# Q and K weights of the fifth ring slot in memory of their own, loaded in passes 1 and 2

## The diff under test

The scratch for dynamic transfers is set to 1,024 bytes of each partition. Slot 4 becomes two tensors of 32 KB per partition, one for Q and K, which is allocated outside the graph stage's memory, and one for V and O, which stays where the slot was. The eight pieces of Q and K of group 4 are issued in chunks 4, 5, 7 and 8, in the passes 1 and 2 of the graph stage. Slot 4 now holds four experts in place of five, two in each half, so that slot 1 takes four in place of three. The total of the transfers is the same.

```diff
+        early = [(AREA_SLOT + 1, w, k) for w in (0, 1) for k in range(NC)]
...
                 if 3 <= q < 7:
                     load_piece(sp, a, late, *keys[2 * (q - 3) + part])
+                if q in (4, 5, 7, 8):
+                    load_piece(sp, a, late, *early[2 * (4, 5, 7, 8).index(q) + part])
...
     parts = late["ring"][r]
-    part, at = divmod(start, 4 * WM // len(parts))
+    part, at = divmod(start, parts[0].shape[1])
...
-PLACES = [(r, i, i * EW) for r in SLOTS_ORDER for i in range(PLACES_IN_SLOT)][:EXPERTS]
+HALF_PLACES = (0, EW, 2 * WM, 2 * WM + EW)
+PLACES = [(r, i, at) for r in SLOTS_ORDER
+          for i, at in enumerate(HALF_PLACES if r == AREA_SLOT + 1 else range(0, PLACES_IN_SLOT * EW, EW))][:EXPERTS]
...
         for n in range(AREA_SLOT + 1, GROUPS_A):
-            load_group(sp, a, late, n, range(4))
+            load_group(sp, a, late, n, range(2, 4) if n == AREA_SLOT + 1 else range(4))
...
-                [m.sb(f"ring{KEYS_SLOT}_{w}", [P, 2 * WM]) for w in ("qk", "vo")], [m.sb(f"ring{AREA_SLOT}", [P, 4 * WM])]],
+                [m.sb(f"ring{KEYS_SLOT}_{w}", [P, 2 * WM]) for w in ("qk", "vo")], [m.sb(f"ring{AREA_SLOT}", [P, 4 * WM])],
+                [m.sb(f"ring{AREA_SLOT + 1}_qk", [P, 2 * WM])]],
...
-        late["ring"] += [[m.sb(f"ring{r}", [P, 4 * WM])] for r in range(AREA_SLOT + 1, RING)]
+        late["ring"][AREA_SLOT + 1].append(m.sb(f"ring{AREA_SLOT + 1}_vo", [P, 2 * WM]))
...
-    nc = bacc.Bacc("TRN2", target_bir_lowering=False, num_devices=1)
+    nc = bacc.Bacc("TRN2", target_bir_lowering=False, num_devices=1, dynamic_dma_scratch_size=1024)
```

## The program it belongs to

```python
# per core: x is (2, 32, 512), ctx_4096 is (2, 16, 512)
x = x + graph_attention(ctx_4096, layernorm(x))      # two graph passes, conv, instance norm
# self-attention: 32 heads of 128, causal
h = layernorm(x)
q, k, v = h @ wq, h @ wkv[:, :4096], h @ wkv[:, 4096:8192]
x = x + softmax(q @ k.T * scale, causal) @ v @ wo
# experts: 2 shared and 16 routed, all of them computed and weighted by the gate
h = layernorm(x)
gate = top2(softmax(h @ router_w + router_b) + router_bias)
x = x + sum(gate[e] * ((silu(h @ w1[e] + b1[e]) * (h @ w2[e] + b2[e])) @ w3[e] + b3[e]))
```

## Where the time went without the edit

| what | us |
|---|---|
| median of 3 runs (lowest to highest) | 403.86 (403.42 to 404.18) |
| time of the profiled execution | 407.41 |
| span of its slowest core, core 2 | 405.6 |
| spans of the eight cores | 392.5 to 405.6 |
| PE busy on core 2 | 287.4 (71%) |
| DVE busy on core 2 | 242.5 (60%) |
| first matmul of the self-attention on core 2 | at 275.8 |
| last matmul group of the experts on core 2 | at 399.45, 1.94 long |

### Its profile

The page is one execution under the profiler, slowest core; times in us unless marked ns, Lnnn a source line. Parts: engine busy times, 40 slices in busy tenths (PEclk is TensorE's granted clock), DMA queues, the critical chain, the costliest instruction groups (busy, mean ns, idle before and its releaser), DMA issues.

```text
span 405.6 us, 14024 instructions; the slowest of 8 cores (392.5 to 405.6 us)
## 1 busy us (share of the span) xinstructions
PE 287.4 (71%) x5778; PEld 224.2 (55%) x5778; DVE 242.5 (60%) x852; ACT 130.2 (32%) x393; POOL 147.9 (36%) x292
## 2 busy tenths in 40 slices
PE   0022352465978897699979997528999998759775
PEld 0022352355867786589866887515567776335331
DVE  6997986699557688765883699461332253244101
ACT  0910401111535443655564666400211111121101
POOL 0662304374599554793477645222000000000000
PEclk9999956555997899898996999956999999869969
DMA  2377000533057610661038788939599999999960
GB/s 31 30 224 228 2 4 6 61 41 41 5 74 107 101 34 13 104 75 17 4 49 182 166 201 199 292 111 266 159 249 278 287 282 303 271 271 270 266 172 13
DMA packets 153349, 55.64 MB, mean 137 GB/s; under 512 B 103171, under 2 KB 138223, under 8 KB 153286
## 3 DMA queue, kind: packets, MB, share of 16 engines
q1 hardware_dynamic: 145574, 54.57, 55.5%
q10 hardware_dynamic: 7712, 0.19, 1.1%
HBM read 48.70 MB, written 0.26 MB: 121 GB/s over the span
## 4 chain that ended last, share of the span: by engine, by line
PE 31%; SPq 27%; DVE 13%; issue 7%; POOL 7%; DMA 4%; ACT 1%; POOLq 0%; DVEq 0%; ACTq 0%
SPq L1342 10%; SPq L1402 6%; SPq L1401 3%; SPq L1340 3%; PE ps_v L1072 3%; PE ps_acc L1072 3%; PE ps_t L966 2%; DVE ring L1118 2%; PE ps_t L983 2%; DVE ring L1105 2%; SPq L1360 2%; SPq L1400 2%; DMA ring<-L_ffn_ew 2%; PE ps_acc L1765 2%; POOL dif L667 2%
## 5 line engine op out<-in xcount | busy, mean ns | idle before, releaser
L796 POOL TENSOR_TENSOR pn<-e,oz 128x480 f32<-128x480 f32 x44 | 45.0, 1022 | 3.4
L783 POOL TENSOR_TENSOR e<-fs,mx 128x160 f32<-128x160 f32 x44 | 20.9, 474 | 47.5 <-DVE mx L1221 47.4
L1236 DVE STREAM_TRANSPOSE pt<-pn 128x512 f32<-128x512 f32 x44 | 30.8, 701 | 7.4 <-POOL pn L796 5.3
L868 ACT ACTIVATE e<-e 128x160 f32<-128x160 f32 x44 | 14.8, 336 | 60.9 <-POOL e L783 60.9
L1729 POOL MEMSET e_mhalf<- 64x1 f32 x1 | 0.1, 97 | 80.5 <-DVE x L1672 80.5
L1217 DVE TENSOR_REDUCE fs<-ps_qk 128x160 f32<-128x480 f32 x22 | 14.3, 651 | 19.7 <-PE ps_qk L1039 19.6
L1049 PE MATMUL ps_o<-wc,ring 128*128 128x32 f16 (+1 forms) x352 | 25.4, 190 | 0.5 <-issue 0.4
L1050 PE MATMUL ps_o<-wc,ring 128*128 128x32 f16 (+1 forms) x352 | 25.4, 190 | 0.0
L1050 PE MATMUL ps_pt<-wc,ring 128*128 128x32 f16 (+1 forms) x352 | 24.8, 189 | 0.3 <-issue 0.3
L1049 PE MATMUL ps_pt<-wc,ring 128*128 128x32 f16 (+1 forms) x352 | 24.7, 189 | 0.0
L1481 PE MATMUL ps_qk<-ring,a_hT 128*64 128x256 f32 x192 | 24.4, 410 | 0.5 <-ACT a_hT L1597 0.5
(11 more groups left out here) (377 smaller groups left out, 830.3 us busy)
## 6 DMA issues: line engine op xcount, KB each, us to landing
ring<-L_attn_wkv SPq DMA_DIRECT2D x48, 256.0 KB, 5.8
ring<-L_ffn_ew SPq DMA_DIRECT2D x48, 256.0 KB, 6.3
ring<-L_attn_wq SPq DMA_DIRECT2D x24, 256.0 KB, 4.8
ring<-L_attn_wo SPq DMA_DIRECT2D x24, 256.0 KB, 6.2
ring<-ring_vo SPq DMA_DIRECT2D x40, 64.0 KB, 2.5
ring<-dif SPq DMA_DIRECT2D x40, 64.0 KB, 3.5
ring_qk<-L_attn_wq SPq DMA_DIRECT2D x8, 256.0 KB, 5.3
ring_qk<-L_attn_wkv SPq DMA_DIRECT2D x8, 256.0 KB, 4.4
```

What stands on the lines that cost most here:

```text
L783: pool.tensor_tensor(e[:, x % 3, :, :], fs[:, x % 2, :, :], mx[:, x % 2, :].unsqueeze(2).to_broadcast([P, GB, K]), ALU.subtract).then_inc( ...
L796: pool.tensor_tensor(pn[:, x % 2, :, 0:PB * K].rearrange("p u (i k) -> p u i k", i=PB), e[:, x % 3, :, :].unsqueeze(2).to_broadcast([P, GB ...
L1236: dve.transpose(pt[:, x % 2, :], pn[:, x % 2, :, :].rearrange("p u c -> p (u c)")).then_inc(S["pt_ready"], 1)
```

## Measured

The kernel now needs 0.56% less time.

The changed kernel takes 403.33 us (median of 20 runs; lowest 399.99), the kernel before 404.74 us over 20 runs. The ratio is 0.9944, with a 95% interval from 0.9921 to 0.9967: about 2.3 us faster, where 4.3 were forecast (399.6 of 403.86, a ratio of 0.9895). The ratio is taken from undisturbed executions alone, so it is not the quotient of the two medians.

The account below looks back on a forecast made before the run. TensorE bounds the attention, the weight stream the experts, and the slowest core the time. Core 2's 405.6 us less core 0's 400.5 gives 5.1, less 0.8 for the graph stage; 403.86 less about 4.2 gives 399.6 us (396.8 to 403.2).

Parts of the forecast that it names:

- TensorE is the limit of the attention: Attention, 296 to 340 us: TensorE is busy 42.80 of 44 us, so earlier weights bring nothing there.
- The last weights land earlier, and the waits of TensorE for the experts' weights go: Experts: moving 2.1 MB into the graph stage lands the last experts about 7 us earlier, removing waits of 1.70 and 2.94 us.
- Waiting also costs clock: Experts, core 2: without the longer wait, its 3.68 us group saves another 1.7 us, and a slow group behind some 0.9.
- The slowest core sets the time: Whole program: core 2 falls from 405.6 to some 398.5 us, core 0 stays at 400.5, so the gain is 5.1 us.
- The cost in the graph stage: Graph stage: eight more issues in front of chunk transfers take back perhaps 0.8 us of the gain.
- The way to the other side: Passes 1 and 2: pieces delay awaited chunk transfers by 7 us, experts return 4.6: 406.2 us; slower by over 0.2%, chance 0.09.
- 399.6 us, at most 403.2: Whole kernel: forecast time 399.6 us, 396.8 to 403.2 in 8 of 10 cases.

## Looking back

### Why the gain was half of what was forecast

The main cause: the kernel gained in the experts what was expected, and the early loads took about half of it back in the graph stage, where 0.8 us had been allowed for them. With the same eight pieces issued ahead of the first chunk, at an idle time of the DMA engines, the kernel took 0.9867 and 0.9891 of the time before in two comparisons; as the change places them it took 0.9944, 0.9918 and 0.9952. Set against the changed kernel measured beside it, the placement is worth 0.5% and 0.6%, that is 2.1 to 2.5 us (95% intervals 0.3 to 4.1 and 1.0 to 4.0). What grew in the graph stage is TensorE's idle time at the borders between its blocks of 256 instructions, because the packet with the next block started later: 1.39 to 1.46 us behind the start of the block before with four early pieces in pass 1, 1.15 to 1.26 us without.

Point by point:

- *TensorE is the limit of the attention.* Right. The attention took 80.6 us in the mean of the cores before and 80.4 after.
- *The last weights land earlier, and the waits of TensorE for the experts' weights go.* Right. The last expert's weights landed at 380.7 us in the mean of the cores in place of 387.0, 6.3 us earlier where about 7 had been expected. The waits were 2.24 us in the mean of the cores (6.06 on the worst) and are zero on all eight; the experts went from 34.3 to 31.0 us. With the new memory layout but the pieces loaded late, the waits were there (3.1 us) and the time was 0.9974 (0.9943 to 1.0006) of before.
- *Waiting also costs clock: a group of 16 matmuls took 3.68 us behind the longest wait.* Right. Without the wait it takes 1.90 us, and the granted clock of the slowest core from 380 to 394 us rose from 0.76 to 1.00, which is 2.4 GHz throughout. On core 2 the experts went from 38.9 to 30.8 us, 8.1 us where the waits and the slow groups had been put at about 7. Of the 3.3 us of the mean core 2.24 us are waits; the rest was not traced group by group.
- *The slowest core sets the time, and a core without waits gains nothing, so the program gains about 5.1 us less the cost in the graph stage.* The 5.1 us held: with the pieces at the start the kernel gained 1.1 to 1.3%, 4.4 to 5.4 us. That it held so closely is partly luck, as it was the difference of two cores in a single execution.
- *The cost in the graph stage is perhaps 0.8 us, for eight more issues in front of chunk transfers.* This step failed. It had no row under it, and the place of the pieces moved the time by 2.1 to 2.5 us. Pass 1 took 48.1 to 48.6 us in the mean of the cores in six profiles without early pieces there, and 50.0 to 50.3 us in five with them: 1.8 us. Four in pass 2 cost at most some tenths; eight there cost about 1 us, so the kernel with all eight in pass 2 (0.9937 and 0.9936) was no better than the change that the intervals resolve. With all eight behind the last chunk transfer of pass 1, where none of them stands in front of a chunk transfer of that pass, the kernel still took 0.9952 of the time before, and pass 1 took 50.3 us. Loading the pieces twice, which keeps the cost and drops the gain, made 1.0043 (0.9998 to 1.0088), against 0.9974 with the same layout and the pieces loaded only late.
- *The way to the other side: the pieces delay the chunk transfers that TensorE waits for.* The direction was right and the mechanism wrong. TensorE has no wait for a chunk transfer from 112 to 158 us, in pass 1, in any profile, and the wait for the first chunk of pass 2 stayed at 3.1 to 3.4 us. Instead TensorE stands idle for longer at fixed places of its instruction stream, with no semaphore that it waits for: 4.0 to 4.9 us in pass 1 without early pieces, 5.3 to 5.8 with four, 6.4 with eight. That is 1.2 us of the 1.8 that four cost. The rest lies in its busy time, 41.2 to 42.0 us with four and 40.7 to 41.0 without, for about the same work; the granted clock of the pass was 0.80 to 0.84 against 0.83 to 0.86. No run separates the two. The idle time is on the way to pass 2: VectorE waited for TensorE 7.9 to 8.4 us in pass 1 with four pieces, 5.9 to 6.6 us without.
- *399.6 us, at most 403.2.* The measured 403.33 us is 3.7 us above the forecast and 0.1 us above the range. The cost in the graph stage is the main part of it. Another 0.9 us is the base: the time before was itself 404.74 us over 20 runs, not 403.86. The profiled execution of before, from which all terms were read, took longer than any of the three timed runs (407.41 against 404.18 us at most), and a difference of spans in it was taken off the median of the others.

What the idle time is can be read from the traces. TensorE stops at the borders of blocks of 256 of its instructions, and goes on 1.1 to 1.7 us after a packet of the instruction queue has landed: so it was in all 319 idle times of 0.15 us or more that no semaphore ended, from 112 to 158 us, in eleven profiles and on every core with complete records. One border falls behind the 25th of a run of 48 matmuls that no semaphore wait separates. The mean break there was 0.2 to 0.7 us without early pieces in pass 1 and 0.8 to 1.5 us with four. On one core of the changed kernel the packet for it started 3.58 us after TensorE had begun the block before, took 1.00 us, and TensorE stood idle for 2.85 us; on a core of the kernel with the pieces at the start the packet started after 1.50 us, took 1.03 us, and the idle time was 0.20 us. The page of the profile shows the queue (q8); its 46 packets have 16,384 bytes each:

```profile
q8 instruction: 46, 0.75, 0.8%
```

The Trainium skill's page "Runtime: NRT & Kernel Launch", section "Instruction fetch mechanics", states that an engine refills its instructions in blocks of 16 KiB, 256 instructions, over a DMA queue of its own, and that the cost of crossing a block is "mostly hidden". The packet size and the distance between the borders agree with it. That the crossing is hidden does not hold in this pass: TensorE stood idle for 4.0 to 4.9 us of 48 even without early pieces, and the measurement decides.

Two things stay open. That the packets start later because they stand behind the pieces in the DMA engines is likely, since the delay follows the number of pieces in both passes (in pass 2 it is 0.78 to 0.91 us without, 0.87 to 0.99 with four and 1.33 and 1.34 with eight), but no trace shows that queue. And no run took instructions away from TensorE, which would show what the idle time is worth to the whole kernel.

### What to carry to other kernels

A load that moves from a full stretch to one where no engine waits for a transfer is not free: look at how much idle time the busiest engine has there that no semaphore ended, and whether it comes at equal distances in its instruction stream. An engine that runs through many short instructions also lives on a stream of DMA packets, its own instructions. Prefer a stretch in which that stream rests. Here the eight loads issued at 38 to 43 us had landed by 50 us, the first packet of TensorE's instruction queue came at 54.5 to 56.6 us, and no cost of theirs was measured; four of them in the pass from 112 to 162 us cost 1.8 us. Take a gain and the time that it is subtracted from out of the same kind of number: spans of one profiled execution do not add to a median of others.

### What the runs showed of the hardware

- A run of 48 matmuls with no semaphore between them breaks, where it breaks, behind the same instruction, for 0.2 to 1.4 us without early pieces in pass 1 and for up to 2.85 us with them. On 20 of 48 cores without such pieces it does not break.
- The next 256 instructions of TensorE were fetched while it ran the current 256: the packet started 1.2 us (mean without early pieces) after the block had begun, took 1.1 to 1.2 us, and TensorE went on 1.4 us (median) after it had landed where it had to wait. Added up, a block of 256 instructions that TensorE runs through in less than about 3.8 us leaves it idle here (an estimate from these three).
- The cost of early pieces in pass 1 was about the same for four between the chunk transfers (50.0 to 50.2 us) and for eight behind them (50.3 us, one profile): it did not follow the bytes.
- The start of the attention differs between the cores of one execution by 5 to 10 us with the same code (270.2 to 277.8 us before), while the attention itself differs by 1 us (80.0 to 81.0). Which core is the slowest is therefore mostly decided in the graph stage.
